# Down products two blocks behind the up products, with PSUM banks and first w2 loads rearranged

## What was changed

The down products of block i-2, rather than i-1, follow the up products of block i; so hT has three buffers and the gathers of w2, of the rows and the additions to the output move back by a block. Up sums use five banks (0, 1, 2, 6, 7) in place of three, and down sums one pair (4, 5) in place of two. The residual reads the PSUM pair first and releases it before it waits for the rows of b2, gamma and beta. All four chunks of the first expert's w2 are loaded behind the first three gathers of tokens (before: two ahead of the last scatters, two behind the second gather), and w1's last chunk is loaded two steps earlier. From the eleventh own tile on, the root of the states' variance is worked out on VectorE in place of GpSimd. xrow has seven buffers in place of six.

```diff
--- before.py
+++ after.py
@@ -34,7 +34,10 @@
 CH = 8192
 NCA = 3
 
-NXR = 6
+VR = 10
+
+UP_BANKS = (0, 1, 2, 6, 7)
+NXR = 7
 NID = 8
 XB = 6
 
@@ -229,7 +232,7 @@
     ffn = ExitStack()
     w1b = sb("w1b", [128, (NCH - NCA) * CH], BF16, ffn)
     w2sb = sb("w2sb", [128, NCH * CH], BF16, ffn)
-    hT = [sb(f"hT_{i}", [128, 32 * BLK], BF16, ffn) for i in range(2)]
+    hT = [sb(f"hT_{i}", [128, 32 * BLK], BF16, ffn) for i in range(3)]
     oh = sb("oh", [128, NB * E], F32, ffn)
     b1a = sb("b1a", [128, 32 * E], F32, ffn)
     b1x = sb("b1x", [128, 32 * E], F32, ffn)
@@ -252,7 +255,7 @@
 
     def up_psum(i):
 
-        return pall[:, (i % 3) * 512:(i % 3) * 512 + BLK]
+        return pall[:, UP_BANKS[i % 5] * 512:UP_BANKS[i % 5] * 512 + BLK]
 
     with nc.Block() as block:
 
@@ -390,19 +393,17 @@
                     q.dma_start(w1_chunk(c), w1t[c * 128:(c + 1) * 128, :]).then_inc(w1p, 16)
                 if 0 <= t - 22 < NV:
                     norm_of_xmid(t - 22)
-                if 0 <= t - 21 < NV:
+                if 0 <= t - 21 < VR:
                     root_of_states(t - 21)
                 if 0 <= t - 20 < NV:
                     add_beta(t - 20)
                 if 0 <= t - 26 < NV:
                     scatter_ids(t - 26)
-                if t == NU + 3:
+                if t == NU + 1:
                     q.wait_ge(dimm, 16 * NT)
                     q.dma_start(w1b[:].rearrange("p (c f) -> p c f", c=NCH - NCA),
                                 w1t[NCA * 128:NCH * 128, :].rearrange("(c p) f -> p c f", p=128)
                                 ).then_inc(w1q, 16)
-                    first_w2(0)
-                    first_w2(1)
             q.wait_ge(zer, 3)
 
             def gather_ids(j):
@@ -444,9 +445,9 @@
                     gather_w(w1_chunk(c), w1t, w1l[c], i + 1, c)
 
             def next_w2(i, c):
-                if 1 <= i < NB:
-                    q.wait_ge(w2m, NCH * (i - 1) + c + 1)
-                    gather_w(w2sb[:, c * CH:(c + 1) * CH], w2t, w2l[c], i, c)
+                if 2 <= i <= NB:
+                    q.wait_ge(w2m, NCH * (i - 2) + c + 1)
+                    gather_w(w2sb[:, c * CH:(c + 1) * CH], w2t, w2l[c], i - 1, c)
 
             q.wait_ge(scat, 32 * NV)
             q.wait_ge(tbx, 1)
@@ -459,13 +460,13 @@
             q.wait_ge(dmp, 16)
             gather_x(0)
             gather_x(1)
-            first_w2(2)
-            first_w2(3)
             gather_x(2)
+            for i in range(4):
+                first_w2(i)
             for j in range(3, NID):
                 gather_ids(j)
             q.wait_ge(tbw, 1)
-            for i in range(NB + 2):
+            for i in range(NB + 3):
                 for c in range(NCH):
                     next_w1(i, c)
                     if c == 0:
@@ -475,10 +476,10 @@
                             gather_ids(i + NID)
                     next_w2(i, c)
                     if c == 1:
-                        if i >= 2:
-                            add_out(i - 2)
-                        if 1 <= i <= NB:
-                            gather_rows(i - 1)
+                        if i >= 3:
+                            add_out(i - 3)
+                        if 2 <= i <= NB + 1:
+                            gather_rows(i - 2)
             q.wait_ge(yadd, 16 * NB)
 
         @block.tensor
@@ -605,8 +606,8 @@
                 w = w1_chunk(c)
                 for m in range(8):
                     i = 32 * j + 8 * c + m
-                    if i >= 3:
-                        t.wait_ge(gel, i - 2)
+                    if i >= 5:
+                        t.wait_ge(gel, i - 4)
                     for kk in range(FC):
                         at = (m * FC + kk) * 128
                         ins = t.matmul(up_psum(i), w[:, at:at + 128],
@@ -617,8 +618,8 @@
             def down(j, c):
 
                 t.wait_ge(gel, 32 * j + 8 * c + 8)
-                if c == 0 and j >= 2:
-                    t.wait_ge(psv, j - 1)
+                if c == 0 and j >= 1:
+                    t.wait_ge(psv, j)
                 if j > 0:
                     t.wait_ge(w2l[c], 16 * j)
                 else:
@@ -626,17 +627,17 @@
                 for kk in range(8 * c, 8 * c + 8):
                     for dh in range(2):
                         at = kk * D + dh * 512
-                        ins = t.matmul(bank(4 + 2 * (j % 2) + dh), hT[j % 2][:, kk * BLK:(kk + 1) * BLK],
+                        ins = t.matmul(bank(4 + dh), hT[j % 3][:, kk * BLK:(kk + 1) * BLK],
                                        w2sb[:, at:at + 512], start=(kk == 0), stop=(kk == 31))
                 ins.then_inc(w2m, 1)
 
             transpose_block(0)
-            for i in range(NB + 1):
+            for i in range(NB + 2):
                 for c in range(NCH):
                     if i < NB:
                         up(i, c)
-                    if i > 0:
-                        down(i - 1, c)
+                    if i >= 2:
+                        down(i - 2, c)
                     if c == 2 and i + 1 < NB:
                         transpose_block(i + 1)
 
@@ -752,11 +753,11 @@
             s.activation(warm[:], ones8[:, 0:1], AF.Gelu)
             for i in range(NB):
                 s.wait_ge(b1s, i + 1)
-                if i >= 2:
-                    s.wait_ge(w2m, NCH * (i - 1))
+                if i >= 3:
+                    s.wait_ge(w2m, NCH * (i - 2))
                 for m in range(32):
                     s.wait_ge(w1m, 32 * i + m + 1)
-                    s.activation(hT[i % 2][:, m * BLK:(m + 1) * BLK], up_psum(32 * i + m), AF.Gelu,
+                    s.activation(hT[i % 3][:, m * BLK:(m + 1) * BLK], up_psum(32 * i + m), AF.Gelu,
                                  bias=b1c[i % 2][:, m:m + 1]).then_inc(gel, 1)
 
         @block.vector
@@ -836,6 +837,19 @@
                 after()
                 ends(v_.bn_aggr(mv_s[v % 2][:], bst[:]), mvs)
 
+            def root_of_states(v):
+                y = rs2[:]
+                after()
+                ends(v_.tensor_scalar(v_h[:], mv_s[v % 2][:, 1:2], EPS1, 0.5, ALU.add, ALU.mult))
+                after()
+                ends(v_.tensor_scalar(y.bitcast(I32), v_h[:].bitcast(I32), -0.5, SEED, ALU.mult, ALU.add))
+                for i in range(3):
+                    after()
+                    ends(v_.scalar_tensor_tensor(v_t[:], y, v_h[:], y, ALU.mult, ALU.mult))
+                    after()
+                    ends(v_.scalar_tensor_tensor(y if i < 2 else rss[v % 2][:], v_t[:], 1.5, y,
+                                                 ALU.subtract, ALU.mult))
+
             def mid(v):
                 x = xp[v % 4]
                 st = tokens_psum(v)
@@ -847,7 +861,8 @@
                 ends(v_.scalar_tensor_tensor(st, st, mv_s[v % 2][:, 0:1], pair(gam_r),
                                              ALU.subtract, ALU.mult))
                 v_.wait_ge(bta[v % 2], 16 * (v // 2 + 1))
-                v_.wait_ge(rsd, v + 1)
+                if v < VR:
+                    v_.wait_ge(rsd, v + 1)
                 after()
                 ends(v_.scalar_tensor_tensor(pair(x), st, rss[v % 2][:], pair(x), ALU.mult, ALU.add),
                      ymid)
@@ -897,6 +912,8 @@
                 k, s = step // 4, step % 4
                 if 0 <= step - 21 < NV:
                     moments_of_states(step - 21)
+                    if step - 21 >= VR:
+                        root_of_states(step - 21)
                 if step < NU:
                     scan(k, 2 * s)
                 if 0 < step < 3:
@@ -1017,9 +1034,10 @@
             def residual(j):
 
                 after()
-                ends(v_.tensor_tensor(tb[j % 2][:], bank(4 + 2 * (j % 2), 2), rowc[:, 0:D], ALU.add))
-                after()
-                ends(v_.tensor_tensor(tb[j % 2][:], tb[j % 2][:], xrow[j % NXR][:], ALU.add), psv)
+                ends(v_.tensor_tensor(tb[j % 2][:], bank(4, 2), xrow[j % NXR][:], ALU.add), psv)
+                v_.wait_ge(rowl, 16 * (j + 1))
+                after()
+                ends(v_.tensor_tensor(tb[j % 2][:], tb[j % 2][:], rowc[:, 0:D], ALU.add))
 
             def normalise(j):
                 y = rs2[:]
@@ -1042,7 +1060,6 @@
 
             def finish(j):
                 v_.wait_ge(w2m, NCH * (j + 1))
-                v_.wait_ge(rowl, 16 * (j + 1))
                 if j >= 2:
                     v_.wait_ge(yadd, 16 * (j - 1))
                 residual(j)
@@ -1050,9 +1067,9 @@
 
             bias_of(0)
             keep_block(0)
-            for i in range(NB + 2):
-                if i >= 2:
-                    finish(i - 2)
+            for i in range(NB + 3):
+                if i >= 3:
+                    finish(i - 3)
                 if i + 1 < NB:
                     bias_of(i + 1)
                     keep_block(i + 1)
```

## What the kernel has to compute

```python
# state-space part
h = layernorm(x)
decays = sigmoid(h @ Wd + bd); inj = h @ Wi + bi
state[t] = decays[t] * state[t-1] + inj[t]
x = x + (layernorm(state) * gamma + beta + h)
# experts, top 2 of 8 for each token
xf = layernorm(x)
gates = softmax(top2(xf @ router_w))
h_e = gelu(xf @ w1[e] + b1[e])            # 1024 -> 4096
res = xf + h_e @ w2[e] + b2[e]            # 4096 -> 1024
y = sum over e of gates[e] * (normed(res) * gamma[e] + beta[e])
x = x + y
```

## Where the time went without the edit

| | us |
|---|---|
| median of 3 executions | 1925.49 |
| lowest, highest | 1915.01, 1930.7 |
| profiled execution: its own time | 1925.67 |
| span of the slowest core (core 5) | 1924.1 |
| span of the fastest core (core 3) | 1800.0 |
| TensorE busy (matmuls) | 1511.2 |
| ScalarE, VectorE, GpSimd busy | 639.5, 662.1, 684.3 |
| DMA moved | 234.03 MB, mean 122 GB/s |

### Profiler output for the unedited kernel

One profiled execution on the slowest core, in us unless ns is written; L12 is line 12 of the kernel. 1 busy time (PEld: TensorE's weight loads), 2 busy tenths in 40 slices (PEclk: granted clock), 3 DMA queues, 4 the chain that ended last, 5 costly groups with the idle time before them and its releaser, 6 DMA issues.

```text
span 1924.1 us, 39239 instructions; the slowest of 8 cores (1800.0 to 1924.1 us)
## 1 busy us (share of the span) xinstructions
PE 1511.2 (79%) x14488; PEld 1017.2 (53%) x14488; DVE 662.1 (34%) x1355; ACT 639.5 (33%) x1524; POOL 684.3 (36%) x885
## 2 busy tenths in 40 slices
PE   3699887312789878879977887898799879869993
PEld 1344443212566656546654665666466557646671
DVE  2565777651042223224222422322242233224323
ACT  2466564321333323223322332332233223223330
POOL 1000367663344333324432442433244334324331
PEclk9899988556899989989988998999899889989997
DMA  9672455577315983992499399349926985991111
GB/s 217 154 142 89 134 139 147 148 150 136 84 23 81 167 198 62 172 170 71 75 168 200 62 172 168 75 85 168 182 36 96 171 179 94 171 176 34 24 24 22
DMA packets 79113, 234.03 MB, mean 122 GB/s; under 512 B 47120, under 2 KB 47888, under 8 KB 69712
## 3 DMA queue, kind: packets, MB, share of 16 engines
q0 software_dynamic: 65440, 190.61, 56.7%
q1 hardware_dynamic: 12480, 39.72, 6.4%
q10 hardware_dynamic: 1008, 1.19, 0.2%
HBM read 1415.26 MB, written 35.13 MB: 754 GB/s over the span
## 4 chain that ended last, share of the span: by engine, by line
PE 50%; DMA 32%; POOL 7%; issue 5%; DVE 4%; ACT 2%; another core or an unknown queue 0%; POOLq 0%; DVEq 0%; SPq 0%; ACTq 0%
PE pall L612 22%; PE pall L629 19%; DMA w2sb<-w2t,idxw 16%; PE pall L507 7%; DMA w1a<-w1t,idxw 7%; DMA w1b<-w1t,idxw 5%; DMA x<-ssm_x 2%; POOL p_t L323 2%; ACT hT L759 1%; DMA ids_scr<-tg,slot 1%; POOL p_y L322 1%; DVE xp L852 1%; POOL ids_scr L357 1%; DVE bst L778 1%; PE pall L591 1%
## 5 line engine op out<-in xcount | busy, mean ns | idle before, releaser
L759 ACT ACTIVATE hT<-pall,b1c 128x128 bf16<-128x128 f32 x1248 | 429.6, 367 | 1018.9 <-PE pall L612 958.7
L629 PE MATMUL pall<-w2sb,hT 128*128 128x512 bf16 x2496 | 601.5, 397 | 81.0 <-DMA w2sb<-w2t,idxw 80.1
L612 PE MATMUL pall<-xT,w1a 128*128 128x128 bf16 x7488 | 479.8, 224 | 89.7 <-ACT hT L759 58.2
L612 PEld LDWEIGHTS pall<-xT,w1a 128*128 128x128 bf16 x7488 | 448.5, 100 | 138.5 <-issue 112.7
L629 PEld LDWEIGHTS pall<-w2sb,hT 128*128 128x128 bf16 x2496 | 247.1, 102 | 371.9 <-issue 134.9
L438 POOL DMA_INDIRECT w2sb<-w2t,idxw x152 | 157.0, 1033 | 331.6 <-PE pall L629 311.5
L507 PE MATMUL pall<-xnT,wdi_b 128*128 128x512 bf16 x1024 | 241.5, 395 | 1.4 <-ACT xnT L669 1.4
L1020 DVE TENSOR_TENSOR tb<-pall,rowc 128x1024 f32<-128x1024 f32 x39 | 47.8, 1225 | 537.7 <-DMA rowc<-rowt,idxrow 392.3
L438 POOL DMA_INDIRECT w1a<-w1t,idxw x114 | 118.0, 1035 | 258.4 <-PE pall L612 248.7
L612 PE MATMUL pall<-xT,w1b 128*128 128x128 bf16 x2496 | 164.3, 228 | 41.7 <-DMA w1b<-w1t,idxw 30.4
L1015 DVE COPY xT<-pall 128x1024 bf16<-128x1024 bf16 x39 | 27.0, 692 | 452.8 <-PE pall L591 439.7
(11 more groups left out here) (133 smaller groups left out, 1013.8 us busy)
## 6 DMA issues: line engine op xcount, KB each, us to landing
x<-ssm_x SPq DMA_DIRECT2D x32, 512.0 KB, 6.1
xp<-ssm_x SPq DMA_DIRECT2D x16, 512.0 KB, 7.1
xp<-bet_r POOLq DMA_DIRECT2D x16, 512.0 KB, 5.7
out<-xp SPq DMA_DIRECT2D x16, 512.0 KB, 5.8
w2sb<-w2t POOLq DMA_DIRECT2D x4, 2048.0 KB, 31.1
w1a<-w1t POOLq DMA_DIRECT2D x3, 2048.0 KB, 18.7
wdi_b<-WdWi POOLq DMA_DIRECT2D x8, 512.0 KB, 20.9
xn_scr<-xr SPq DMA_DIRECT2D x16, 256.0 KB, 7.3
```

Source lines behind the costliest of these rows:

```text
L612: ins = t.matmul(up_psum(i), w[:, at:at + 128], xT[j % 2][:, kk * BLK:(kk + 1) * BLK], start=(kk == 0), stop=(kk == FC - 1))
L629: ins = t.matmul(bank(4 + 2 * (j % 2) + dh), hT[j % 2][:, kk * BLK:(kk + 1) * BLK], w2sb[:, at:at + 512], start=(kk == 0), stop=(kk == 31))
L759: s.activation(hT[i % 2][:, m * BLK:(m + 1) * BLK], up_psum(32 * i + m), AF.Gelu, bias=b1c[i % 2][:, m:m + 1]).then_inc(gel, 1)
```

## Expected

TensorE was taken to bound the expert part, with idle time waiting for weights and for Gelus to free up banks. Terms -50 -25 +10 +2 = -63 gave 1863 us, range 1815 to 1910.

## On the chip

New time over old: 0.9464, so faster.

The changed kernel took 1820.53 us, the median of 10 executions, against 1924.02 us for the kernel before, also of 10. The ratio is 0.9464, 95% interval 0.9424 to 0.9505: 103 us less. All ratios here are taken without the executions in which one die ran at a lower clock, so they can differ a little from the quotient of the medians. The prediction was 1863 us in a range of 1815 to 1910, so the time lies inside, near the fast end.

The account below looks back on a forecast made before the run.

Parts of the forecast that it names:

- The term for w2: At seven expert changes, TensorE's waits for w2 fall from 80.1 to about 30 us: -50 us.
- the w1 waits: At expert changes, waits for w1 stay: 30.4 us on the last chunk, 5.49 us in one wait on the others.
- the term for the lag: Down products a block later: w2 enters a queue drained of w1 and no longer pays for its backlog, -50 us.
- Gelu waits: In the expert blocks, five up banks ride out most of the 62.0 us TensorE waits for Gelus: -25 us.
- The handover: Last scatters gain about 17 us, but block 1's w1 gather stands behind four w2 chunks: block 1 some 10 us later, net.
- the tail of the state-space part: VectorE waited 3.45 us a step for the root; about -1 us in each of six steps, counted within the +10.
- The single down pair: In the last two blocks, one pair of down banks adds 2 us.
- The rival: At expert changes w2 stays late, waits at 80 us, w1's grow, handover costs 20: about 1950 us; slower given 0.08.

## Looking back

### Why the prediction was right, and where it was short

**The main cause.** The gain is mostly the second block of lag between the up products and the down products. Put alone on the kernel before, it took the ratio to 0.9632, 70 us of 1901; with the lag alone undone the rest of the change kept a ratio of only 0.9858. It works as forecast: w2 is freed and wanted a block later than w1, so its chunks queue less behind w1's. On each chip the cores of one die show waits of TensorE for ScalarE's Gelu to free an up bank, and those of the other die hardly any. On the other die, where nothing but the lag plays a part, the same core of the same chip waited 103.2 us for w2 without the lag and 49.6 us with it.

**The term for w2.** Forecast: the w2 waits of the slowest core fall from 80.1 to about 30 us, which saves 50 us, and the w1 waits stay. In the trace of the changed kernel the same core still waits 58.0 us for w2, 22 us less than before, and on no core did the w2 waits fall by more than 40.3. With the lag alone (on another chip) the slowest core waited 31.9 us for w2, which is the forecast figure, but still 65.9 us for Gelus. The step that was off is the adding up of the two terms. The account that fits both traces is that with more banks the blocks are shorter, the queue has less time for each chunk, and part of the w2 waits comes back; on one chip and core they are 22.3 us with three banks and 42.6 us with five (the latter with the first loads where they were).

**What the term for the lag left out.** The forecast counted -50 us for the lag; measured were about -70 (ratio 0.9632 with it alone). On the die without Gelu waits, two things beside the w2 waits of 53.6 us show up: 24.3 us of w1 waits, which the prediction held fixed (80.4 and 24.1 to 64.7 and 15.5), and 24 us of busy time of the matmuls. The latter is TensorE's granted clock. It fell to its lower level in waits for weights, and the 16 down products behind one took 5.3 us in place of 3.62. A wait costs more than its idle time here, and the prediction counted the idle time only. This term was mis-sized, too small by some 20 us at the slowest core.

**Gelu waits.** Forecast: five up banks save 25 us of the 62.0 us of Gelu waits. With three banks put back in the changed kernel the ratio was 0.9620, against 0.9464 and 0.9506 for the whole change in two sets of executions: 1.1 to 1.6%, 21 to 30 us. Another pair gives a little more: the lag alone had 0.9632, the lag with five banks and with six roots on VectorE 0.9396. That is 45 us, of which the roots are about 10. So the size was right, 21 to 35 us. The prediction spoke of the kernel as a whole, though, and the waits stood on one die only: 42.3 to 65.3 us on cores 4 to 7, at most 0.2 us on the others. That these held the slowest core is luck as far as the prediction goes, which had not looked at the other die. Only part of the 62.0 us could be won, as it said, since a core with Gelu waits has fewer waits for weights: 102.9 us for Gelus and 22.3 for w2 with three banks, 7.0 and 46.9 with five. The five banks also have 32.4 us put down to issue, and the three 9.7.

**The handover** from the state-space part to the expert blocks. Forecast: block 1 starts some 10 us later, as its w1 gather now stands behind four w2 chunks. On the slowest core it started at 494.67 us in place of 493.63. The mechanism was right: with the first loads put back where they were, block 1 started at 482.93 us rather than 495.78, so the new order costs 13 us (14.6 as a mean of eight cores on one chip). The step that was off is the tail of the state-space part, counted at 1 us for each of six roots moved to VectorE: it brought block 1 forward by 10 us (492.94 to 482.93 us), 9.0 on one chip. The two nearly cancel. The part of the change that sets the first w2 loads behind the tokens is thus a loss, hidden by the root. Without it the kernel took 1790.26 us, ratio 0.9396 (0.9333 to 0.9460); that interval touches those of the whole change, so the loss stands on the starts of block 1.

**The single down pair.** Forecast: 2 us lost in the last two blocks, as a block's down products wait until VectorE has read the ones before. Measured: 3.4 us.

**The rival** (w2 late for its new place as well, with w2 waits at 80 us and a time of 1950 us) did not come: w2 waits fell on every core, by 13 to 40 us.

Sum by the runs: about -70 for the lag, -21 to -35 for the banks, +4 to +6 for handover, tail and pair together. That makes -85 to -101; the first runs gave -103, and the forecast was -63. The time lies inside the range because the range was wide: the sum was 40 us short. Some 20 of these lie in the lag and 6 to 8 in the handover and the pair; how the rest is shared between the lag and the banks no run tells.

### What to carry to other kernels

When two weight streams share one queue and both are swapped at the same event, space their consumers so that the queue is through with one stream before the other enters it. That can be worth more than the idle time in the trace: here TensorE's granted clock fell in the waits, and the matmuls behind them ran at the lower level (24 us of busy time beside 78 us of idle time on one core). Look at all cores before adding up waits: the slowest die may have a wait that the others lack, and relieving it brings back part of another (w2 waits of 22.3 us with three banks, 46.9 with five). And a transfer moved out of the way of an early need stands in the way of the next one: here a gather that moves nothing took 43.01 us to land behind four chunks, and 18.61 behind two.

### What the runs showed of the hardware

- On the cores of one die (4 to 7 in the first runs, 0 to 3 in the later ones) Gelus started late: over 0.42 us after the start of their sum's last matmul in place of 0.32, up to 3.7 us in the kernel before, some 350 to 560 times in an execution (175 to 213 without the w2 gathers). On the other die this happened not once in the kernel before, and at most 43 times in the others. The late ones come some four times a block, and were due at most 1.3 us behind the start of a gather issued by GpSimd, also one that moves no data, and they went where the gather was taken away (places 3, 19 and 26 of the 32). What makes the dies differ was not found.
- On that die TensorE, with five banks, has small stops put down to issue (22.2 us in 36 waits on core 5 in the first runs) in place of most of the Gelu waits.
- TensorE's granted clock fell to its lower level inside a wait of 8.39 us. It was 0.66 as a mean over the 5.2 us behind the wait, and 1.00 over the same work later (3.6 us).
